# Gate logits taken from eight more columns of the value and output products

## The chip, the cores and the metric

The kernel runs on one core of a Trainium2 chip. The metric is the device time in microseconds, as the median of three runs.

## The reference

The input x has shape (16, 256, 256): 16 batches of 256 tokens with 256 features. Attention with 16 heads of 16 features, a residual and a layer norm give x1; a mixture of 8 experts (top 2 of 8, a fixed capacity for each expert), a residual and a second layer norm follow.

```python
q, k, v = (proj(w_q), proj(w_k), proj(w_v))            # x @ w.T, by heads
probs = softmax((q @ k.T) * SCALE)
y  = x + (probs @ v) @ w_o.T
x1 = layernorm(y)                                      # (y - mean) / sqrt(var + eps)
gates = softmax(x1 @ gating_w)                         # 4096 tokens x 8 experts
topk_w, topk_idx = top_k(gates, 2)
norm_w = topk_w / (sum(topk_w) + 1e-8)
# each token goes to its two experts, if they have room (position < capacity)
out = layernorm(x1 + sum of norm_w * (relu(x1 @ w1 + b1) @ w2 + b2))
```

## The kernel before

Matrices are split into a high and a low part, and each product is three matmuls (high·high, high·low, low·high). The attention stage is a timetable of turns: a batch enters every eight turns, and in each turn every engine does its part for whatever batch is due there. A turn holds one pair of heads of the scores of one batch (for the maximum, on VectorE) and one pair of the shifted scores of another (for the exponential, on ScalarE); projections, transposes, the output product, layer norm and routing are laid into the turns by the constants `XT` to `LIST`. After layer norm x1 is transposed (`X1T`), split, and multiplied with the gate matrix, which is repeated to 128 columns (`LG`); the two largest logits, the position in the expert's list and the list entry follow (`CH`, `POS`, `LIST`). When all list entries are written, the expert stage begins: it gathers rows by list and runs both layers expert by expert. Eight PSUM banks are shared; a semaphore ahead of each product says that its bank was read out.

Of the kernel before, what the change touches and what calls it, by code (L numbers as in the profile page):

```python
# [24 lines left out]
P = 128  # L25
# [3 lines left out]
GW = 128  # L29
# [11 lines left out]
def build(nc, x_d, wq_d, wk_d, wv_d, wo_d, gw_d, w1_d, b1_d, w2_d, b2_d, out_d):  # L41
# [34 lines left out]
    with top:  # L76
# [11 lines left out]
        gathered = [sem(f"gathered{c}") for c in range(NC)]  # L88

# [25 lines left out]
def attention(nc, g):  # L115
# [9 lines left out]
    XB, SB, VB = 7, 3, 3  # L125
# [3 lines left out]
    with ctx:  # L129
# [9 lines left out]
        wT_hi = sb("wT_hi", [P, 4, DK, D], F32R)  # L139
        wT_lo = sb("wT_lo", [P, 4, DK, D], F32R)  # L140
        b1_raw = sb("b1_raw", [NE * FT, P])
        gate_raw = sb("gate_raw", [P, DK, NE])
        gate_hi = sb("gate_hi", [P, DK, GW // NE, NE], F32R)
        gate_lo = sb("gate_lo", [P, DK, GW // NE, NE], F32R)
# [31 lines left out]
        x1T_f = sb("x1T_f", [P, DK, S])  # L176
        x1T_hi = sb("x1T_hi", [P, DK, S], F32R)
        x1T_lo = sb("x1T_lo", [P, DK, S], F32R)
# [54 lines left out]
        x1T_ready, x1T_copied, x1T_hi_done, x1T_lo_done = sem("x1T_ready"), sem("x1T_copied"), sem("x1T_hi_done"), sem("x1T_lo_done")  # L233
        lg_ready, mx_done, ix_done, ixf_done, hot_done = sem("lg_ready"), sem("mx_done"), sem("ix_done"), sem("ixf_done"), sem("hot_done")
# [14 lines left out]
        UT, AT, O, LN, X1, X1T, LG, CH, POS, LIST = 35, 37, 38, 41, 45, 46, 49, 52, 54, 58  # L249
        LAST = 8 * (NB - 1) + LIST + 2  # L250
        TAIL, LTAIL = NB - 2, NB - 4
# [12 lines left out]

        def by_feature(t, w, c):

            return t[:, w, c].rearrange("p (x r h) -> p x h r", h=HH // 2, r=R) if w < 2 else t[:, w, c]
# [12 lines left out]
        def _(sp):  # L280
# [16 lines left out]
            for turn in range(LAST + 1):  # L297
                n = due(turn, -14, NB)
                if n is not None:
                    if n >= XB:  # L300
                        sp.wait_ge(y_done, n - XB + 1)
                    load_x(n)
# [9 lines left out]
                n = due(turn, X1T, NB)  # L312
# [39 lines left out]
        def _(pool):  # L352
# [19 lines left out]
            pool.wait_ge(consts_ready, 6)  # L372

            def entries(m):
                e, s, it = ex[m % 2], slot[m % 2], item[m % 4]
                pool.wait_ge(ex_done, m + 1)
# [55 lines left out]
            for turn in range(LAST + 1):  # L432
                m = due(turn, LN + 1, NB)
                if m is not None:
                    pool.wait_ge(mv_done, m + 1)
                    pool.wait_ge(x1_done, m)
                    nc.gpsimd.tensor_scalar(veps[:, :], mv[:, :, 1], EPS, None, ALU.add).then_inc(veps_done, 1)
# [6 lines left out]
                n = due(turn, XT, NB)  # L444
                if n is not None:
                    pool.wait_ge(xT_copied, n + 1)
                    if n >= 2:
                        pool.wait_ge(v_ready, n - 1)
                    nc.gpsimd.tensor_copy(xT_hi[n % 2][:, :, :], xT_f[:, :, :]).then_inc(xT_hi_done, 1)
                n = due(turn, XT + 1, NB)  # L450
                if n is not None:
                    pool.wait_ge(xT_hi_done, n + 1)
                    nc.gpsimd.tensor_tensor(xT_lo[n % 2][:, :, :], xT_f[:, :, :], xT_hi[n % 2][:, :, :].bitcast(F32),
                                            ALU.subtract).then_inc(xT_lo_done, 1)
                m = due(turn, X1T, TAIL)
                if m is not None:
                    pool.wait_ge(x1T_copied, m + 1)
                    pool.wait_ge(lg_ready, m)
                    nc.gpsimd.tensor_copy(x1T_hi[:, :, :], x1T_f[:, :, :]).then_inc(x1T_hi_done, 1)
                m = due(turn, X1T + 1, TAIL)  # L460
                if m is not None:
                    pool.wait_ge(x1T_hi_done, m + 1)
                    nc.gpsimd.tensor_tensor(x1T_lo[:, :, :], x1T_f[:, :, :], x1T_hi[:, :, :].bitcast(F32),
                                            ALU.subtract).then_inc(x1T_lo_done, 1)
# [15 lines left out]
        def _(act):  # L480
# [5 lines left out]
            for w in range(4):  # L486
# [4 lines left out]
                if w == 0:  # L491
                    xT_copy(0)
            act.wait_ge(b1T_ready, 1)
            nc.scalar.activation(b1T[:, :], banks[0][:, 0:NE * FT], ACT.Copy).then_inc(b1T_done, 1)
            act.wait_ge(gate_loaded, 16)
            nc.scalar.activation(gate_hi[:, :, :, :], gate_raw[:, :, :].unsqueeze(2).to_broadcast([P, DK, GW // NE, NE]),
                                 ACT.Copy).then_inc(gate_done, 1)
# [12 lines left out]
            for turn in range(LAST + 1):  # L510
                p = pair_of(turn, ST0, NB)
# [7 lines left out]
                m = due(turn, CH + 1, NB)  # L519
                if m is not None:  # L520
                    act.wait_ge(dmx_done, m + 1)
                    if m >= 2:
                        act.wait_ge(weight_done, m - 1)
                    nc.scalar.activation(ex[m % 2][:, :, :], dmx[:, :, :], ACT.Exp).then_inc(ex_done, 1)
                n = due(turn, V + 1, NB)
                if n is not None:
                    act.wait_ge(v_ready, n + 1)
                    if n >= VB:
                        act.wait_ge(pv_ready, QUADS * (n - VB + 1))
                    for c in range(QC):  # L530
                        dst = v_aug[n % VB][:, c, :, 0:R].rearrange("p (h y) r -> p y h r", y=4)
                        src = banks[BB][:, c * D:c * D + D].rearrange("p (y h r) -> p y h r", y=4, r=R)
                        ins = nc.scalar.activation(dst, src, ACT.Copy)
                    ins.then_inc(v_done, 1)
# [7 lines left out]
                if m is not None:  # L542
                    act.wait_ge(shift_done, m + 1)
                    if m >= 2:
                        act.wait_ge(x1T_ready, m - 1)
# [6 lines left out]
                if m is not None:  # L552
                    act.wait_ge(aT_ready, m + 1)
                    act.wait_ge(o_ready, m)
                    nc.scalar.activation(aT_hi[:, :, :], bank(BA, a=DK), ACT.Copy).then_inc(aT_hi_done, 1)
                m = due(turn, X1T, NB)
                if m is not None:
                    act.wait_ge(x1T_ready, m + 1)
                    act.wait_ge(x1T_lo_done, m)
                    if m < TAIL:  # L560
                        nc.scalar.activation(x1T_f[:, :, :], bank(BB, a=DK), ACT.Copy).then_inc(x1T_copied, 1)
                    else:
                        act.wait_ge(lg_ready, m)
                        nc.scalar.activation(x1T_hi[:, :, :], bank(BB, a=DK), ACT.Copy).then_inc(x1T_hi_done, 1)
# [27 lines left out]
        def _(dve):  # L592
            nc.vector.memset(ones_f[:, :, :], 1.0).then_inc(ones_ready, 1)
            for w in range(4):
                dve.wait_ge(wT_hi_done, w + 1)
                for c in range(DK):
# [4 lines left out]
            nc.vector.tensor_tensor(gate_lo[:, :, :, :], gate_raw[:, :, :].unsqueeze(2).to_broadcast([P, DK, GW // NE, NE]),  # L601
                                    gate_hi[:, :, :, :].bitcast(F32), ALU.subtract).then_inc(gate_done, 1)
            for i in range(VB):
                nc.vector.memset(v_aug[i][:, :, :, R:2 * R], 1.0).then_inc(v_ones, 1)
            dve.wait_ge(consts_ready, 6)
# [6 lines left out]
            def heads_out(m):  # L612
                dve.wait_ge(uT_ready, m + 1)
                dve.wait_ge(attn_done, m)
                for c in range(QC):
                    sums = banks[(BA, BB)[c]].rearrange("p (u r) -> p u r", r=32)[:, :, R]
                    nc.vector.reciprocal(rec[:, c, :], sums).then_inc(rec_done, 1)
                dve.wait_ge(aT_ready, m)
                for c in range(QC):
                    dve.wait_ge(rec_done, QC * m + c + 1)  # L620
                    dst = attn[:, c, :].rearrange("p (y h r) -> p h y r", y=4, r=R)
                    src = banks[(BA, BB)[c]].rearrange("p (h y r) -> p h y r", y=4, r=32)[:, :, :, 0:R]
                    rc = rec[:, c, :].rearrange("p (h y) -> p h y", y=4).unsqueeze(3).to_broadcast([P, 4, 4, R])
                    ins = nc.vector.tensor_tensor(dst, src, rc, ALU.mult)
                ins.then_inc(attn_done, 1)

            def largest(m):
                lg = banks[BA].rearrange("p (c e) -> p c e", e=GW)
                dve.wait_ge(lg_ready, m + 1)
                dve.wait_ge(dmx_done, m)  # L630
                for c in range(QC):
                    ins = nc.vector.max(mx[:, c, :], lg[:, c, 0:NE])
# [3 lines left out]
                for c in range(QC):  # L636
                    ins = nc.vector.max_index(ix[:, c, :], mx[:, c, :], lg[:, c, 0:NE])
                ins.then_inc(ix_done, 1)

            def chosen(m):  # L640
                dve.wait_ge(mx_done, m + 1)
                dve.wait_ge(ex_done, m)
# [34 lines left out]
            def last_entries(m):  # L677
                e, it = ex[m % 2], item[m % 4]
                dve.wait_ge(ex_done, m + 1)
# [26 lines left out]
            for turn in range(LAST + 1):  # L706
                p = pair_of(turn, S0, NB)
# [29 lines left out]
                if m is not None:  # L737
                    for c in range(QC):
                        dve.wait_ge(y_done, m + 1)
                        nc.vector.bn_stats(stats[:, c, :], y[:, c, :]).then_inc(stats_done, 1)  # L740
                    dve.wait_ge(shift_done, m)
                    for c in range(QC):
# [3 lines left out]
                m = due(turn, UT, NB)  # L746
                if m is not None:
                    heads_out(m)
# [594 lines left out]
```

## Time and profile before

| | |
|---|---|
| time, median of 3 runs | 961.98 us (956.89 to 962.9) |
| the profiled execution | 960.6 us, its span 958.9 us |
| mean granted TensorE clock | 0.938 |
| TensorE busy (matmuls) | 837.7 us, 87% of the span |
| VectorE, ScalarE, GpSimd busy | 559.4, 460.2, 425.3 us |
| attention stage, up to the expert stage's first transposes | about 0 to 441 us |

The second part of the page cuts the span into 40 slices of 24 us and gives the busy share of each in tenths:

```profile
PE 4578999999999987724999999999999999999960
DVE 3356676677777775452455455555555555555425
ACT 3036665666666666422344344443444434444326
POOL 2000225555656655654244444444444444444235
PEclk9569998999999999956999999999999999999985
```

PE is TensorE, DVE VectorE, ACT ScalarE and POOL GpSimd; PEclk is the granted clock in tenths of full speed. The attention stage fills the first slices, the dip in slices 16 to 19 is its tail, and the expert stage follows.

### The profile page before, as it was taken

What the parts mean: (1) busy time and instruction counts of PE and PEld (TensorE: products, weight loads), DVE (VectorE), ACT (ScalarE), POOL (GpSimd) and SP (SyncE); (2) the same over time, 40 slices, a digit from 0 to 9 for tenths busy, and PEclk for the clock granted to TensorE, in tenths of its full rate; (3) what the DMA queues carried; (4) which work ended last, traced back from release to release, by engine and by line L of the source; (5) the groups of instructions that cost most, each with busy time, mean ns of one, the idle gap of its engine ahead of it and who ended that gap; (6) DMA issues with size and microseconds to landing.
All of it is one profiled execution on the core that took longest, in us unless ns stands there. A gap on an engine that the chain in (4) does not pass through costs nothing.

```text
span 958.9 us, 19517 instructions
## 1 busy us (share of the span) xinstructions
PE 837.7 (87%) x7441; PEld 753.1 (79%) x7441; DVE 559.4 (58%) x1175; ACT 460.2 (48%) x851; POOL 425.3 (44%) x602
## 2 busy tenths in 40 slices
PE   4578999999999987724999999999999999999960
PEld 4466676767767765524999999999999999999960
DVE  3356676677777775452455455555555555555425
ACT  3036665666666666422344344443444434444326
POOL 2000225555656655654244444444444444444235
PEclk9569998999999999956999999999999999999985
DMA  5765677587775452604325225252252522522238
GB/s 125 100 89 81 116 124 109 85 121 112 109 117 90 92 114 67 200 23 123 90 45 132 46 45 133 45 133 45 45 133 44 133 45 44 133 44 45 24 47 336
DMA packets 68680, 90.77 MB, mean 95 GB/s; under 512 B 10444, under 2 KB 53612, under 8 KB 68460
## 3 DMA queue, kind: packets, MB, share of 16 engines
q1 hardware_dynamic: 51180, 68.47, 33.7%
q0 software_dynamic: 17408, 21.05, 13.7%
q8 instruction: 60, 0.98, 0.5%
q14 instruction: 32, 0.26, 0.1%
HBM read 37.87 MB, written 25.84 MB: 66 GB/s over the span
## 4 chain that ended last, share of the span: by engine, by line
PE 49%; ACT 2%; DMA 1%; POOL 1%; DVE 1%; issue 0%; ACTq 0%; SPq 0%; DVEq 0%; POOLq 0%
PE wide L1259 8%; PE wide L1261 8%; PE wide L1260 8%; PE bank L1281 8%; PE bank L1280 8%; PE bank L1282 8%; PE bank L1242 2%; ACT acc_sb L1168 2%; POOL acc_rows L1096 0%; DMA acc_rows<-o_w,stack 0%; DMA acc_sb<-acc_rows 0%; ACT h L1147 0%; DVE h_hi L1199 0%; DVE stats L1226 0%; DVE g_lo L1189 0%
## 5 line engine op out<-in xcount | busy, mean ns | idle before, releaser
L1096 POOL DMA_INDIRECT acc_rows<-o_w,stack x80 | 139.5, 1743 | 243.2 <-ACT o_w L1160 230.8
L713 DVE TENSOR_REDUCE negm<-wide 128x4 f32<-128x1024 f32 x128 | 156.0, 1221 | 67.1 <-PE wide L842 66.9
L1259 PE MATMUL wide<-g_hi,stack 128*128 128x256 f32 x640 | 186.2, 291 | 3.4 <-DVE g_lo L1189 3.4
L1261 PE MATMUL wide<-g_hi,stack 128*128 128x256 f32 x640 | 182.7, 286 | 0.0
L1260 PE MATMUL wide<-g_lo,stack 128*128 128x256 f32 x640 | 182.7, 285 | 0.0
L1280 PE MATMUL bank<-stack,h_hi 128*128 128x256 f32 x640 | 181.1, 283 | 0.0
L1281 PE MATMUL bank<-stack,h_hi 128*128 128x256 f32 x640 | 181.1, 283 | 0.0
L1282 PE MATMUL bank<-stack,h_lo 128*128 128x256 f32 x640 | 181.1, 283 | 0.0
L1147 ACT ACTIVATE h<-wide,b1T 128x256 f32<-128x256 f32 x320 | 133.3, 471 | 73.4 <-DVE h_hi L1199 31.6
L517 ACT ACTIVATE probs<-wide 128x1024 f32<-128x1024 f32 x128 | 130.9, 1024 | 77.0 <-PE wide L860 74.5
L1160 ACT ACTIVATE o_w<-o_b,stack 128x256 f32<-128x256 f32 x80 | 36.5, 502 | 200.7 <-DVE o_b L1218 196.8
L1259 PEld LDWEIGHTS wide<-g_hi,stack 128*128 128x128 f32 x640 | 124.6, 195 | 4.0 <-DVE g_lo L1189 4.0
L1260 PEld LDWEIGHTS wide<-g_lo,stack 128*128 128x128 f32 x640 | 124.8, 195 | 0.0
L1261 PEld LDWEIGHTS wide<-g_hi,stack 128*128 128x128 f32 x640 | 124.4, 194 | 0.0
L1280 PEld LDWEIGHTS bank<-stack,h_hi 128*128 128x128 f32 x640 | 122.9, 192 | 0.0
L1281 PEld LDWEIGHTS bank<-stack,h_hi 128*128 128x128 f32 x640 | 122.9, 192 | 0.0
L1282 PEld LDWEIGHTS bank<-stack,h_lo 128*128 128x128 f32 x640 | 122.9, 192 | 0.0
L1201 DVE TENSOR_TENSOR h_lo<-h,h_hi 128x512 fp32r<-128x512 f32 x160 | 111.4, 697 | 5.5
L1218 DVE TENSOR_TENSOR o_b<-bank,b_all 128x256 f32<-128x256 f32 x78 | 29.5, 419 | 114.3 <-PE bank L1282 114.3
L1085 POOL DMA_INDIRECT stack<-x_rows,stack x78 | 82.5, 1058 | 24.1 <-issue 23.5
L842 PE MATMUL wide<-stack 48*128 48x256 f32 x512 | 67.3, 345 | 25.7 <-DVE negm L713 11.2
L1199 DVE CAST h_hi<-h 128x512 fp32r<-128x512 f32 x160 | 71.0, 444 | 31.7 <-ACT h L1147 29.4
(169 smaller groups left out, 1479.6 us busy)
## 6 DMA issues: line engine op xcount, KB each, us to landing
stack<-qk SPq DMA_DIRECT2D x96, 256.0 KB, 7.7
w_raw<-in_L_ffn_w SPq DMA_DIRECT2D x16, 1024.0 KB, 5.9
x_sb<-in_L_attn_x SPq DMA_DIRECT2D x16, 256.0 KB, 8.4
x_rows<-x SPq DMA_DIRECT2D x16, 256.0 KB, 4.0
acc_rows<-x SPq DMA_DIRECT2D x16, 256.0 KB, 4.7
acc_sb<-acc_rows SPq DMA_DIRECT2D x8, 512.0 KB, 7.2
out<-acc_sb SPq DMA_DIRECT2D x8, 512.0 KB, 2.7
x_rows<-zrow SPq DMA_DIRECT2D x1, 1280.0 KB, 13.2
```

The costliest lines, as they stand in the source:

```text
L517: nc.scalar.activation(probs[:, i % 4].rearrange("p x c t -> p x (c t)"), shifted_banks(i)[:, :, :], ACT.Exp, scale=SCALE).then_inc(exp_do ...
L713: nc.vector.tensor_reduce(negm[n % 2][:, :, :, u].rearrange("p c x -> p x c"), score_banks(PAIRS * n + u)[:, :, :].rearrange("p x (c t) -> ...
L1085: nc.gpsimd.indirect_dma_start(out=rows[c][:, r, :], out_offset=None, in_=x1_d, in_offset=bass.IndirectOffsetOnAxis(ap=lists[:, e, QC * c ...
L1096: nc.gpsimd.indirect_dma_start(out=acc_d, out_offset=bass.IndirectOffsetOnAxis(ap=lists[:, e, QC * c + r, 0:1], axis=0), in_=o_w[c][:, r, ...
L1147: ins = nc.scalar.activation(h[m % 2][:, i, :], bank(BZ[m], a=2)[:, i, :], ACT.Relu, bias=b1T[:, col:col + 1] if isinstance(col, int) else ...
L1201: nc.vector.tensor_tensor(h_lo[HBUF[c]][:, t, :], h[m % 2][:, :, :], h_hi[HBUF[c]][:, t, :].bitcast(F32), ALU.subtract).then_inc(h_lo_done, 1)
L1259: nc.tensor.matmul(out, w1_hi[:, k, f], G_hi[:, k, :], start=(k == 0), stop=False)
L1260: nc.tensor.matmul(out, w1_hi[:, k, f], G_lo[:, k, :], start=False, stop=False)
L1261: ins = nc.tensor.matmul(out, w1_lo[:, k, f], G_hi[:, k, :], start=False, stop=(k == DK - 1))
L1280: nc.tensor.matmul(out, H_hi[:, f, rs], w2_hi[:, f, :], start=(f == 0), stop=False)
L1281: nc.tensor.matmul(out, H_hi[:, f, rs], w2_lo[:, f, :], start=False, stop=False)
L1282: ins = nc.tensor.matmul(out, H_lo[:, f, rs], w2_hi[:, f, :], start=False, stop=(f == FT - 1))
```

## The change

The logits are linear in x1, and x1 is y less its mean, times a factor of its own row. So x1 @ gate = rstd · (y @ gate − mean · sum(gate)), and y @ gate = x @ gate + attn @ (w_o.T @ gate). The change appends the eight gate columns to the transposed w_v, and the eight columns of w_o.T @ gate, worked out once at the start, to the transposed w_o: the V and O products are 264 columns wide in place of 256. ScalarE copies the x part out with V (`zx`), VectorE adds the two parts (`zy`) and takes off mean · sum(gate) (`lg`); the factor rstd comes in as the scale of the exponential. The transposes of x1, their copies and splits, and the gate products go. V and O each put one half into a bank of its own, in two turns; the timetable is set anew, with routing eight turns earlier.

```diff
-GW = 128
+    XB, SB, VB, ZB = 7, 3, 3, 6
+        wT_hi = sb("wT_hi", [P, 4, DK, D + NE], F32R)
+        wT_lo = sb("wT_lo", [P, 4, DK, D + NE], F32R)
...
-        UT, AT, O, LN, X1, X1T, LG, CH, POS, LIST = 35, 37, 38, 41, 45, 46, 49, 52, 54, 58
+        UT, AT, O, LN, LG, CH, EX, X1, POS, LIST = 35, 37, 38, 40, 41, 42, 45, 46, 46, 50
+        HALVES = (BA, BB)
...
 # GpSimd
-                    nc.gpsimd.tensor_copy(x1T_hi[:, :, :], x1T_f[:, :, :]).then_inc(x1T_hi_done, 1)
-                    nc.gpsimd.tensor_tensor(x1T_lo[:, :, :], x1T_f[:, :, :], x1T_hi[:, :, :].bitcast(F32),
-                                            ALU.subtract).then_inc(x1T_lo_done, 1)
 # ScalarE
-                    nc.scalar.activation(ex[m % 2][:, :, :], dmx[:, :, :], ACT.Exp).then_inc(ex_done, 1)
+                        nc.scalar.activation(ex[m % 2][:, c, :], dmx[:, c, :], ACT.Exp, scale=rstd[:, c:c + 1]).then_inc(ex_done, 1)
+                        nc.scalar.activation(zx[n % ZB][:, c, :], banks[HALVES[c]][:, D:D + NE], ACT.Copy).then_inc(v_done, 1)
-                        nc.scalar.activation(x1T_f[:, :, :], bank(BB, a=DK), ACT.Copy).then_inc(x1T_copied, 1)
 # VectorE
+                    nc.vector.scalar_tensor_tensor(lg[:, c, :], neg_sum[:, :], mv[:, c, 0:1], zy[:, c, :],
+                                                   ALU.mult, ALU.add).then_inc(lg_done, 1)
-                    nc.vector.tensor_tensor(y[:, :, :], bank(BA, a=QC), x_sb[m % XB][:, :, :], ALU.add).then_inc(y_done, 1)
+                    for c in range(QC):
+                        dve.wait_ge(o_ready, QC * m + c + 1)
+                        nc.vector.tensor_tensor(y[:, c, :], banks[HALVES[c]][:, 0:D], x_sb[m % XB][:, c, :], ALU.add)
+                        nc.vector.tensor_tensor(zy[:, c, :], banks[HALVES[c]][:, D:D + NE], zx[m % ZB][:, c, :], ALU.add).then_inc(y_done, 1)
 # TensorE
-                return product(banks[bk][:, c * D:c * D + D], split_pairs(
+                return product(banks[bk][:, 0:D + NE], split_pairs(
-                    transpose4(BB, x1[m % 2]).then_inc(x1T_ready, 1)
-                    by_row_tile(BB, xT_hi[n % 2], xT_lo[n % 2], 2, 0)
-                    by_row_tile(BB, xT_hi[n % 2], xT_lo[n % 2], 2, 1).then_inc(v_ready, 1)
...
+                for c in range(QC):
+                    n = due(turn, V + c, NB)
...
+                        by_row_tile(HALVES[c], xT_hi[n % 2], xT_lo[n % 2], 2, c).then_inc(v_ready, 1)
+                for c in range(QC):
+                    m = due(turn, O + c, NB)
...
+                        by_row_tile(HALVES[c], aT_hi, aT_lo, 3, c).then_inc(o_ready, 1)
-                        ins = product(banks[BA][:, c * GW:c * GW + GW], split_pairs(
-                            lambda i: x1T_hi[:, i, c * P:c * P + P], lambda i: x1T_lo[:, i, c * P:c * P + P],
-                            lambda i: gate_hi[:, i, :, :].rearrange("p t e -> p (t e)"),
-                            lambda i: gate_lo[:, i, :, :].rearrange("p t e -> p (t e)")))
```

## Rows read from the trace of the kernel before

**Rows 1.** 48 us: busy PE, PEld, DVE, ACT, POOL, clock; and one tile's operation.

```profile
216.00:264.00 48.00, 45.55 (x468) 35.38 (x468) 34.76 (x84) 29.98 (x47) 29.08 (x74) 1.00 0.74 111
...
L459 POOL CAST x1T_hi<-x1T_f x2: 609/610/612, 229.7 to 251.9; 128x512 fp32r<-128x512 f32 x2
```

**Rows 2.** Timeline of TensorE (start us, busy us), around one gate product.

```profile
250.00 0.66 PE L813 MATMUL bank<-ident,x 128*128 128x128 f32 x4
...
259.31 0.33 PE L804 MATMUL bank<-gate_hi,x1T_hi 128*128 128x128 f32 x1
...
260.13 0.51 PE L842 MATMUL wide<-stack 48*128 48x256 f32 x4
```

**Rows 3.** Timeline of VectorE in the tail, the last batch's statistics and choice.

```profile
408.59 0.74 DVE L740 BATCH_NORM_STATS2 stats<-y 128x6 f32<-128x256 f32 x2
...
409.26 0.30 DVE L744 BATCH_NORM_AGGREGATE mv<-stats 128x2 f32<-128x6 f32 x2
...
418.35 0.15 DVE L643 TENSOR_TENSOR dmx<-mx 128x16 f32<-128x16 f32 x1
```

More of the change, by code:

```diff
@@ L88, in build @@
         gathered = [sem(f"gathered{c}") for c in range(NC)]
+        added = [sem(f"added{c}") for c in range(NC)]
         stack = [sb(f"stack{i}", [P, H // 2, 2, S], F32R) for i in range(3)]
@@ L175, in attention @@
         x1 = [sb(f"x1{i}", [P, QC, D]) for i in range(2)]
-        x1T_f = sb("x1T_f", [P, DK, S])
-        x1T_hi = sb("x1T_hi", [P, DK, S], F32R)
-        x1T_lo = sb("x1T_lo", [P, DK, S], F32R)
+        zx = [sb(f"zx{i}", [P, QC, NE]) for i in range(ZB)]
+        zy = sb("zy", [P, QC, NE])
+        lg = sb("lg", [P, QC, NE])
         mx = sb("mx", [P, QC, NE])
@@ L263, in from_bank, with gate_columns @@
             return t.rearrange("p (x h r) -> p x h r", h=HH // 2, r=R) if w < 2 else t
+        def gate_columns(t, w):
+            return t[:, w, :, D:D + NE]
         def by_feature(t, w, c):
-            return t[:, w, c].rearrange("p (x r h) -> p x h r", h=HH // 2, r=R) if w < 2 else t[:, w, c]
+            t = t[:, w, c, 0:D]
+            return t.rearrange("p (x r h) -> p x h r", h=HH // 2, r=R) if w < 2 else t
         def score_banks(i):
@@ L300, in _ @@
                     if n >= XB:
-                        sp.wait_ge(y_done, n - XB + 1)
+                        sp.wait_ge(y_done, QC * (n - XB + 1))
                     load_x(n)
@@ L311, in _ @@
                                          src[PAIRS * x:PAIRS * (x + 1), :].bitcast(F32)).then_inc(shift_in, 16)
-                n = due(turn, X1T, NB)
+                n = due(turn, X1 + 1, NB)
                 if n is not None:
@@ L371, in _ @@
             nc.gpsimd.memset(seen[0][:, :], 0.0).then_inc(consts_ready, 1)
-            pool.wait_ge(consts_ready, 6)
+            nc.gpsimd.memset(neg_ones[:, :], -1.0).then_inc(consts_ready, 1)
+            pool.wait_ge(consts_ready, 7)
             def entries(m):
                 e, s, it = ex[m % 2], slot[m % 2], item[m % 4]
-                pool.wait_ge(ex_done, m + 1)
+                pool.wait_ge(ex_done, QC * (m + 1))
                 pool.wait_ge(den_done, m)
@@ L432, in _ @@
             for turn in range(LAST + 1):
+                n = due(turn, XT, NB)
+                if n is not None:
+                    pool.wait_ge(xT_copied, n + 1)
+                    if n >= 2:
+                        pool.wait_ge(v_ready, QC * (n - 1))
+                    nc.gpsimd.tensor_copy(xT_hi[n % 2][:, :, :], xT_f[:, :, :]).then_inc(xT_hi_done, 1)
+                n = due(turn, XT + 1, NB)
+                if n is not None:
+                    pool.wait_ge(xT_hi_done, n + 1)
+                    nc.gpsimd.tensor_tensor(xT_lo[n % 2][:, :, :], xT_f[:, :, :], xT_hi[n % 2][:, :, :].bitcast(F32),
+                                            ALU.subtract).then_inc(xT_lo_done, 1)
                 m = due(turn, LN + 1, NB)
@@ L436, in _ @@
                     pool.wait_ge(x1_done, m)
+                    pool.wait_ge(ex_done, QC * m)
                     nc.gpsimd.tensor_scalar(veps[:, :], mv[:, :, 1], EPS, None, ALU.add).then_inc(veps_done, 1)
@@ L492, in _ @@
                     xT_copy(0)
-            act.wait_ge(b1T_ready, 1)
-            nc.scalar.activation(b1T[:, :], banks[0][:, 0:NE * FT], ACT.Copy).then_inc(b1T_done, 1)
             act.wait_ge(gate_loaded, 16)
-            nc.scalar.activation(gate_hi[:, :, :, :], gate_raw[:, :, :].unsqueeze(2).to_broadcast([P, DK, GW // NE, NE]),
-                                 ACT.Copy).then_inc(gate_done, 1)
+            nc.scalar.activation(gate_columns(wT_hi, 2), gate_raw[:, :, :], ACT.Copy).then_inc(gate_done, 1)
             def qk_hi(n, w, ready, done):
@@ L510, in _ @@
             for turn in range(LAST + 1):
+                if turn == K + 2:
+                    act.wait_ge(b1T_ready, 1)
+                    nc.scalar.activation(b1T[:, :], banks[0][:, 0:NE * FT], ACT.Copy).then_inc(b1T_done, 1)
+                    act.wait_ge(wog_ready, 1)
+                    nc.scalar.activation(gate_columns(wT_hi, 3), banks[3][:, 0:DK * NE].rearrange("p (c e) -> p c e", e=NE),
+                                         ACT.Copy).then_inc(wog_hi_done, 1)
+                    nc.scalar.activation(neg_sum[:, :], banks[3][:, DK * NE:DK * NE + NE], ACT.Copy).then_inc(neg_sum_done, 1)
                 p = pair_of(turn, ST0, NB)
@@ L518, in _ @@
                                          scale=SCALE).then_inc(exp_done, 1)
-                m = due(turn, CH + 1, NB)
+                m = due(turn, EX, NB)
                 if m is not None:
                     act.wait_ge(dmx_done, m + 1)
+                    act.wait_ge(rstd_done, m + 1)
                     if m >= 2:
                         act.wait_ge(weight_done, m - 1)
-                    nc.scalar.activation(ex[m % 2][:, :, :], dmx[:, :, :], ACT.Exp).then_inc(ex_done, 1)
[L525 to L529, printed above, removed]
-                    for c in range(QC):
+                    for c in range(QC):
+                        nc.scalar.activation(ex[m % 2][:, c, :], dmx[:, c, :], ACT.Exp, scale=rstd[:, c:c + 1]).then_inc(ex_done, 1)
+                for c in range(QC):
+                    n = due(turn, V + 1 + c, NB)
+                    if n is not None:
+                        act.wait_ge(v_ready, QC * n + c + 1)
+                        if n >= VB:
+                            act.wait_ge(pv_ready, QUADS * (n - VB + 1))
+                        if n >= ZB:
+                            act.wait_ge(y_done, QC * (n - ZB) + c + 1)
                         dst = v_aug[n % VB][:, c, :, 0:R].rearrange("p (h y) r -> p y h r", y=4)
-                        src = banks[BB][:, c * D:c * D + D].rearrange("p (y h r) -> p y h r", y=4, r=R)
-                        ins = nc.scalar.activation(dst, src, ACT.Copy)
-                    ins.then_inc(v_done, 1)
+                        src = banks[HALVES[c]][:, 0:D].rearrange("p (y h r) -> p y h r", y=4, r=R)
+                        nc.scalar.activation(dst, src, ACT.Copy)
+                        nc.scalar.activation(zx[n % ZB][:, c, :], banks[HALVES[c]][:, D:D + NE], ACT.Copy).then_inc(v_done, 1)
                 n = due(turn, MT, NB)
@@ L553, in _ @@
                     act.wait_ge(aT_ready, m + 1)
-                    act.wait_ge(o_ready, m)
+                    act.wait_ge(o_ready, QC * m)
                     nc.scalar.activation(aT_hi[:, :, :], bank(BA, a=DK), ACT.Copy).then_inc(aT_hi_done, 1)
[L556 to L560, printed above, removed]
-                        nc.scalar.activation(x1T_f[:, :, :], bank(BB, a=DK), ACT.Copy).then_inc(x1T_copied, 1)
-                    else:
-                        act.wait_ge(lg_ready, m)
-                        nc.scalar.activation(x1T_hi[:, :, :], bank(BB, a=DK), ACT.Copy).then_inc(x1T_hi_done, 1)
                 m = due(turn, PV0 + 2, NB)
@@ L600, in _ @@
             dve.wait_ge(gate_done, 1)
-            nc.vector.tensor_tensor(gate_lo[:, :, :, :], gate_raw[:, :, :].unsqueeze(2).to_broadcast([P, DK, GW // NE, NE]),
-                                    gate_hi[:, :, :, :].bitcast(F32), ALU.subtract).then_inc(gate_done, 1)
+            nc.vector.tensor_tensor(gate_columns(wT_lo, 2), gate_raw[:, :, :], gate_columns(wT_hi, 2).bitcast(F32),
+                                    ALU.subtract).then_inc(gate_done, 1)
             for i in range(VB):
                 nc.vector.memset(v_aug[i][:, :, :, R:2 * R], 1.0).then_inc(v_ones, 1)
-            dve.wait_ge(consts_ready, 6)
+            dve.wait_ge(consts_ready, 7)
             def qk_lo(n, w, hi_done, lo_done):
@@ L610, in qk_lo, with heads_out @@
                                         qk[n % 2][:, :, QK_HI[w], :].bitcast(F32), ALU.subtract).then_inc(lo_done, 1)
-            def heads_out(m):
+            def heads_out(m, c):
+                sums = banks[HALVES[1 - c]].rearrange("p (u r) -> p u r", r=32)[:, :, R]
                 dve.wait_ge(uT_ready, m + 1)
-                dve.wait_ge(attn_done, m)
-                for c in range(QC):
[L616 to L625, printed above, removed]
@@ L627, in largest @@
-            def largest(m):
-                lg = banks[BA].rearrange("p (c e) -> p c e", e=GW)
-                dve.wait_ge(lg_ready, m + 1)
+                dve.wait_ge(attn_done, QC * m)
+                nc.vector.reciprocal(rec[:, c, :], sums).then_inc(rec_done, 1)
+                dve.wait_ge(aT_ready, m)
+                dve.wait_ge(rec_done, QC * m + c + 1)
+                dst = attn[:, c, :].rearrange("p (y h r) -> p h y r", y=4, r=R)
+                src = banks[HALVES[1 - c]].rearrange("p (h y r) -> p h y r", y=4, r=32)[:, :, :, 0:R]
@@ new lines, in heads_out, with largest @@
+                rc = rec[:, c, :].rearrange("p (h y) -> p h y", y=4).unsqueeze(3).to_broadcast([P, 4, 4, R])
+                nc.vector.tensor_tensor(dst, src, rc, ALU.mult).then_inc(attn_done, 1)
+            def largest(m):
+                dve.wait_ge(mv_done, m + 1)
+                dve.wait_ge(y_done, QC * (m + 1))
+                dve.wait_ge(ix_done, m)
+                if m == 0:
+                    dve.wait_ge(neg_sum_done, 1)
+                for c in range(QC):
+                    nc.vector.scalar_tensor_tensor(lg[:, c, :], neg_sum[:, :], mv[:, c, 0:1], zy[:, c, :],
+                                                   ALU.mult, ALU.add).then_inc(lg_done, 1)
@@ L630, in largest @@
                 dve.wait_ge(dmx_done, m)
                 for c in range(QC):
-                    ins = nc.vector.max(mx[:, c, :], lg[:, c, 0:NE])
+                    dve.wait_ge(lg_done, QC * m + c + 1)
+                    ins = nc.vector.max(mx[:, c, :], lg[:, c, :])
                 ins.then_inc(mx_done, 1)
@@ L636, in largest @@
                 for c in range(QC):
-                    ins = nc.vector.max_index(ix[:, c, :], mx[:, c, :], lg[:, c, 0:NE])
+                    ins = nc.vector.max_index(ix[:, c, :], mx[:, c, :], lg[:, c, :])
                 ins.then_inc(ix_done, 1)
@@ L706, in _ @@
             for turn in range(LAST + 1):
+                if turn == K + 2:
+                    dve.wait_ge(wog_hi_done, 1)
+                    dve.wait_ge(neg_sum_done, 1)
+                    nc.vector.tensor_tensor(gate_columns(wT_lo, 3), banks[3][:, 0:DK * NE].rearrange("p (c e) -> p c e", e=NE),
+                                            gate_columns(wT_hi, 3).bitcast(F32), ALU.subtract).then_inc(wog_lo_done, 1)
                 p = pair_of(turn, S0, NB)
@@ L738, in _ @@
                     for c in range(QC):
-                        dve.wait_ge(y_done, m + 1)
+                        dve.wait_ge(y_done, QC * m + c + 1)
                         nc.vector.bn_stats(stats[:, c, :], y[:, c, :]).then_inc(stats_done, 1)
                     dve.wait_ge(shift_done, m)
+                    dve.wait_ge(lg_done, QC * m)
                     for c in range(QC):
@@ L745, in _ @@
                     ins.then_inc(mv_done, 1)
-                m = due(turn, UT, NB)
-                if m is not None:
-                    heads_out(m)
+                for c in range(QC):
+                    m = due(turn, UT + c, NB)
+                    if m is not None:
+                        heads_out(m, c)
                 m = due(turn, AT, NB)
@@ L755, in _ @@
                 if m is not None:
-                    dve.wait_ge(o_ready, m + 1)
                     dve.wait_ge(x_loaded[m % XB], 16 * (m // XB + 1))
                     dve.wait_ge(x1_done, m)
-                    nc.vector.tensor_tensor(y[:, :, :], bank(BA, a=QC), x_sb[m % XB][:, :, :], ALU.add).then_inc(y_done, 1)
-                m = due(turn, X1T, NB)
-                if m is not None and m >= TAIL:
-                    dve.wait_ge(x1T_hi_done, m + 1)
-                    nc.vector.tensor_tensor(x1T_lo[:, :, :], bank(BB, a=DK), x1T_hi[:, :, :].bitcast(F32),
-                                            ALU.subtract).then_inc(x1T_lo_done, 1)
-                m = due(turn, LG + 1, NB)
+                    dve.wait_ge(v_done, QC * (m + 1))
+                    dve.wait_ge(lg_done, QC * m)
+                    for c in range(QC):
+                        dve.wait_ge(o_ready, QC * m + c + 1)
+                        nc.vector.tensor_tensor(y[:, c, :], banks[HALVES[c]][:, 0:D], x_sb[m % XB][:, c, :], ALU.add)
+                        nc.vector.tensor_tensor(zy[:, c, :], banks[HALVES[c]][:, D:D + NE], zx[m % ZB][:, c, :], ALU.add).then_inc(y_done, 1)
+                m = due(turn, LG, NB)
                 if m is not None:
@@ L797, in _ @@
                     ins.then_inc(xT_ready, 1)
-            pe.wait_ge(b1_loaded, 16)
-            nc.tensor.transpose(banks[0][:, 0:NE * FT], b1_raw[:, :], ident[0:NE * FT, 0:NE * FT]).then_inc(b1T_ready, 1)
             def product(out, pairs):
@@ L836, in scores @@
                     pe.wait_ge(wT_lo_done, 4)
+                    pe.wait_ge(wog_lo_done, 1)
+                    pe.wait_ge(neg_sum_done, 1)
                 pe.wait_ge(max_done, max(i - 1, 0) if i < ALONE else i)
@@ L866, in pv @@
                 if t == 0:
-                    pe.wait_ge(v_done, n + 1)
+                    pe.wait_ge(v_done, QC * (n + 1))
                     if n < VB:
@@ L889, in _ @@
                     pe.wait_ge(max_done, PAIRS * (n + 1))
-                    pe.wait_ge(v_done, min(n + 2, NB))
+                    pe.wait_ge(v_done, QC * min(n + 2, NB))
                     if n >= 2:
-                        pe.wait_ge(attn_done, n - 1)
-                    if n >= 4:
-                        pe.wait_ge(x1T_copied, n - 3)
+                        pe.wait_ge(attn_done, QC * (n - 2) + 1)
+                    if n >= 3:
+                        pe.wait_ge(y_done, QC * (n - 2))
                     for c in range(QC):
@@ L901, in _ @@
                     pe.wait_ge(u_done, 2 * m + 2)
-                    pe.wait_ge(y_done, m)
-                    pe.wait_ge(v_done, min(m + 4, NB))
+                    pe.wait_ge(y_done, QC * m)
+                    pe.wait_ge(v_done, QC * min(m + 4, NB))
                     pe.wait_ge(mT_lo_done, min(m + 2, NB))
-                    if m >= 2:
-                        pe.wait_ge(x1T_copied, m - 1)
-                    if m >= 2:
-                        pe.wait_ge(ix_done, m - 1)
                     for c in range(QC):
                         for t in range(QUADS):
-                            ins = nc.tensor.transpose(banks[(BA, BB)[c]][:, t * P:t * P + P],
+                            ins = nc.tensor.transpose(banks[HALVES[1 - c]][:, t * P:t * P + P],
                                                       u_sb[:, t, c * P:c * P + P], ident[:, :])
@@ L915, in _ @@
                 if m is not None:
-                    pe.wait_ge(attn_done, m + 1)
+                    pe.wait_ge(attn_done, QC * (m + 1))
                     transpose4(BA, attn).then_inc(aT_ready, 1)
-                m = due(turn, X1T, NB)
-                if m is not None:
-                    pe.wait_ge(x1_done, m + 1)
-                    pe.wait_ge(mT_lo_done, min(m + 4, NB))
-                    pe.wait_ge(v_done, min(m + 5, NB))
-                    pe.wait_ge(attn_done, min(m + 2, NB))
-                    pe.wait_ge(x1T_lo_done, m)
-                    transpose4(BB, x1[m % 2]).then_inc(x1T_ready, 1)
                 for t in range(QUADS):
@@ L932, in _ @@
                     pe.wait_ge(seen_done, m + 1)
-                    pe.wait_ge(k_lo_done, min(m + 7, NB))
+                    pe.wait_ge(k_lo_done, min(m + 6, NB))
                     pe.wait_ge(slot_done, m)
@@ L949, in _ @@
                     by_feature_tile(1, n).then_inc(k_ready, 1)
-                n = due(turn, V, NB)
-                if n is not None:
-                    if n >= 2:
-                        pe.wait_ge(mT_lo_done, n - 1)
-                    if n >= 4:
-                        pe.wait_ge(attn_done, n - 3)
-                    if n >= 5:
-                        pe.wait_ge(x1T_copied, n - 4)
-                    pe.wait_ge(wT_lo_done, 3)
-                    by_row_tile(BB, xT_hi[n % 2], xT_lo[n % 2], 2, 0)
-                    by_row_tile(BB, xT_hi[n % 2], xT_lo[n % 2], 2, 1).then_inc(v_ready, 1)
@@ L961, in _ @@
-                m = due(turn, O, NB)
-                if m is not None:
-                    pe.wait_ge(aT_lo_done, m + 1)
-                    by_row_tile(BA, aT_hi, aT_lo, 3, 0)
-                m = due(turn, O + 1, NB)
-                if m is not None:
-                    by_row_tile(BA, aT_hi, aT_lo, 3, 1).then_inc(o_ready, 1)
-                for c in range(QC):
-                    m = due(turn, LG + c, NB)
+                if turn == K + 1:
+                    pe.wait_ge(b1_loaded, 16)
+                    nc.tensor.transpose(banks[0][:, 0:NE * FT], b1_raw[:, :], ident[0:NE * FT, 0:NE * FT]).then_inc(b1T_ready, 1)
+                    pe.wait_ge(gate_loaded, 16)
+                    pe.wait_ge(consts_ready, 7)
+                    for c in range(DK):
+                        for r in range(QC):
+                            nc.tensor.matmul(banks[3][:, c * NE:c * NE + NE], w_raw[:, 3, r, c * P:c * P + P], gate_raw[:, r, :],
+                                             start=(r == 0), stop=(r == QC - 1))
+                    for r in range(DK):
+                        ins = nc.tensor.matmul(banks[3][:, DK * NE:DK * NE + NE], neg_ones[:, :], gate_raw[:, r, :],
+                                               start=(r == 0), stop=(r == DK - 1))
+                    ins.then_inc(wog_ready, 1)
@@ new lines, in _ @@
+                for c in range(QC):
+                    n = due(turn, V + c, NB)
+                    if n is not None:
+                        if n >= 1:
+                            pe.wait_ge(v_done, QC * (n - 1) + c + 1)
+                        if c == 1 and n >= 2:
+                            pe.wait_ge(mT_lo_done, n - 1)
+                        if n >= 4:
+                            pe.wait_ge(y_done, QC * (n - 4) + c + 1)
+                        if c == 0:
+                            pe.wait_ge(wT_lo_done, 3)
+                            pe.wait_ge(gate_done, 2)
+                        by_row_tile(HALVES[c], xT_hi[n % 2], xT_lo[n % 2], 2, c).then_inc(v_ready, 1)
@@ L970, in _ @@
+                for c in range(QC):
+                    m = due(turn, O + c, NB)
                     if m is not None:
                         if c == 0:
-                            pe.wait_ge(x1T_lo_done, m + 1)
-                            pe.wait_ge(y_done, min(m + 2, NB))
-                            pe.wait_ge(ix_done, m)
-                            if m == 0:
-                                pe.wait_ge(gate_done, 2)
-                        ins = product(banks[BA][:, c * GW:c * GW + GW], split_pairs(
-                            lambda i: x1T_hi[:, i, c * P:c * P + P], lambda i: x1T_lo[:, i, c * P:c * P + P],
-                            lambda i: gate_hi[:, i, :, :].rearrange("p t e -> p (t e)"),
-                            lambda i: gate_lo[:, i, :, :].rearrange("p t e -> p (t e)")))
@@ L981, in _ @@
-                        if c == QC - 1:
-                            ins.then_inc(lg_ready, 1)
+                            pe.wait_ge(aT_lo_done, m + 1)
+                            pe.wait_ge(wog_lo_done, 1)
+                        else:
+                            pe.wait_ge(mT_lo_done, min(m + 3, NB))
+                        by_row_tile(HALVES[c], aT_hi, aT_lo, 3, c).then_inc(o_ready, 1)
                 n = due(turn, XT, NB)
@@ L987, in _ @@
                         pe.wait_ge(k_lo_done, n)
-                    if n >= 7:
-                        pe.wait_ge(slot_done, n - 6)
+                    if n >= 6:
+                        pe.wait_ge(slot_done, n - 5)
                     transpose4(BC, x_sb[n % XB]).then_inc(xT_ready, 1)
@@ L1043, in experts @@
         eo_ready, ob_done, ow_done = sem("eo_ready"), sem("ob_done"), sem("ow_done")
-        added = [sem(f"added{c}") for c in range(NC)]
+        added = g["added"]
         BZ, BO, BT = (0, 1, 2, 3), (4, 5), (6, 7)
```

36 lines of the change are left out of this document (7 added, 29 removed).

## The prediction

> In the attention stage TensorE sets the pace: in a 48 us stretch it is busy for 45.55 us, VectorE for 34.76 and ScalarE for 29.98, at a granted clock of 1.00 [rows 1]. One batch enters every 22.2 us (229.7 to 251.9 us) [rows 1]. Its eight turns carry score, maximum, exponential and value work, into which the rest is fitted.
>
> The change removes from each batch the four transposes of x1, 0.66 us, and two gate products; the six matmuls of one take 0.82 us from their start to the next work (259.31 to 260.13) [rows 2]. That is 0.66 + 2 x 0.82 = 2.3 us. It adds eight columns to 24 matmuls, 192 columns where the two products had 1536; at their rate that is an estimate of 0.2 us. Net 2.1 us of TensorE a batch, about 34 us over 16 batches, and it lies on the limiting engine. GpSimd's and ScalarE's work on x1T goes too. VectorE gains about five small operations; its 34.76 of 48 us are 16 us a batch, some 17 after, in a period of 20. So the single score bank's wait for VectorE will show more often, and I expect about 27 of the 34 us to arrive.
>
> In the tail the last batch's logits no longer wait for normalisation, transposes, splits and products. Mean and variance end at 409.56, but the subtraction after the top-k search starts only at 418.35 [rows 3]: 8.8 us, in place of which come two small vector operations and the search. I count 8 us of that. The constants for the gate columns at the start cost about 1 us.
>
> Sum: 962 - 27 - 8 + 1 = 928 us.
>
> The strongest way to a slower time: the V and O products now share both banks with the transposes, and a missed turn in this rotation puts a wait of 3 us into every batch, which outweighs the 2.1 us and ends near 972 us.
>
> I predict 928 us, 912 to 946. Chances: faster by over 1% 0.93, within 1% 0.04, slower by over 1% 0.03.

## The result, and the profile after

The changed kernel takes 974.92 us (median of 10 runs, 972.54 to 979.31) where the kernel before took 962.3 us (median of 10): 1.0142 times as long, with a 95% interval of 1.012 to 1.0164. It is slower.

TensorE does have less to do: 829.0 us of matmuls (7,197 of them) against 837.7 us (7,441). But where [rows 1] showed it busy for 45.55 of 48 us at a clock of 1.00, it is now busy for 40.89 at 0.93 (columns as in [rows 1]):

```profile
216.00:264.00 48.00, 40.89 (x399) 30.73 (x398) 35.70 (x83) 28.16 (x47) 21.64 (x54) 0.93 0.61 101
```

Of what answers to [rows 2], the transposes of x1 and the gate products are gone; the wider V and O matmuls of 264 columns start 0.12 us after one another (413.42, 413.55, 413.67 us in the timeline), as those of 256 columns did (251.43, 251.55, 251.67 us before). For [rows 3], the timeline of VectorE at the last batch:

```profile
429.12 0.74 DVE L745 BATCH_NORM_STATS2 stats<-y 128x6 f32<-128x256 f32 x2
429.79 0.30 DVE L750 BATCH_NORM_AGGREGATE mv<-stats 128x2 f32<-128x6 f32 x2
...
431.24 0.15 DVE L643 TENSOR_TENSOR dmx<-mx 128x16 f32<-128x16 f32 x1
```

Statistics to choice now take 1.2 us (430.09 to 431.24) in place of 8.8. So the tail did gain, and the loss lies before it. Two operations cut the span into stages: the split of a batch's row maxima (`mT_lo`, once a batch, first and last start in the trace) and the expert stage's first transposes. Before:

```profile
L731 DVE TENSOR_TENSOR mT_lo<-bank,mT_hi x16: 402/412/413, 52.0 to 372.2; 16x256 fp32r<-16x256 f32 x16
...
L1242 PE MATMUL bank<-ident,stack x160: 270/272/448, 440.8 to 898.1; 128*128 128x128 f32 x160
```

After:

```profile
L736 DVE TENSOR_TENSOR mT_lo<-bank,mT_hi x16: 402/411/414, 52.1 to 395.6; 16x256 fp32r<-16x256 f32 x16
...
L1237 PE MATMUL bank<-ident,stack x160: 270/272/445, 456.7 to 914.2; 128*128 128x128 f32 x160
```

| us | before | after | difference |
|---|---|---|---|
| first `mT_lo` | 52.0 | 52.1 | 0.1 |
| 15 batches, to the last `mT_lo` | 320.2 | 343.5 | +23.3 |
| tail, to the first transposes of the experts | 68.6 | 61.1 | -7.5 |
| the rest | 518.1 | 518.3 | +0.2 |

All of the loss is in the stretch of 15 batches; in its middle a batch now takes 24.0 us in place of 22.2. What TensorE waited for there, from the waits of the first 470 us (what waited, on what: us in total, times, longest). Before:

```profile
PE wide L842 <- DVE negm L713: 11.2, 18, 2.6
...
PE wide L842 <- DMA stack<-qk: 4.7, 4, 2.2
```

After:

```profile
PE wide L847 <- DMA stack<-qk: 38.3, 13, 3.9
...
PE wide L847 <- DVE negm L718: 11.1, 10, 2.6
```

The wait for VectorE is what it was. New is that the first scores of a batch wait for the six loads that bring its Q and K into the stack: 38.3 us in place of 4.7.

### The profile page after: what moved, and what is told of

Read it like the earlier page. It is cut to its first block, busy times and chain, and to the rows that moved or that the text cites. A ratio compares the mean times of both kernels' runs of the same rounds, so it can differ in the third digit from the quotient of the medians.

```text
span 975.0 us, 19139 instructions
## 1 busy us (share of the span) xinstructions
PE 829.0 (85%) x7197; PEld 739.8 (76%) x7197; DVE 578.6 (59%) x1254; ACT 460.0 (47%) x885; POOL 400.4 (41%) x575
## 3 DMA queue, kind: packets, MB, share of 16 engines
q0 software_dynamic: 17408, 21.05, 13.4%
## 4 chain that ended last, share of the span: by engine, by line
PE 49%; ACT 2%; DMA 1%; POOL 1%; DVE 1%; issue 0%; ACTq 0%; SPq 0%; DVEq 0%; POOLq 0%
PE wide L1254 8%; PE wide L1256 8%; PE wide L1255 8%; PE bank L1276 8%; PE bank L1275 8%; PE bank L1277 8%; PE bank L1237 2%; ACT acc_sb L1163 2%; POOL acc_rows L1091 0%; DMA acc_rows<-o_w,stack 0%; DMA acc_sb<-acc_rows 0%; ACT h L1142 0%; DVE stats L1221 0%; DVE g_lo L1184 0%; POOL rstd L1107 0%
## 5 line engine op out<-in xcount | busy, mean ns | idle before, releaser
L847 PE MATMUL wide<-stack 48*128 48x256 f32 x512 | 69.3, 353 | 56.8 <-DMA stack<-qk 38.3
L847 PEld LDWEIGHTS wide<-stack 48*128 48x128 f32 x512 | 42.0, 204 | 87.9 <-DMA stack<-qk 44.7
L445 POOL CAST xT_hi<-xT_f 128x512 fp32r<-128x512 f32 x16 | 9.8, 611 | 205.3 <-ACT xT_f L482 205.3
```

Of the source, the lines that this page charges most:

```text
L847: ins = nc.tensor.matmul(out[:, x, c * S:c * S + S], st[k, u, 0, c * P:c * P + P], st[k, u, 1, :], start=True, stop=True, tile_position=(H ...
```

## Why the loads come late: the timeline

The sync queue issues these loads, and takes its work in program order. After, its timeline of one batch (start us, us):

```profile
240.99 0.36 SPq L321 DMA_DIRECT2D x_rows<-x  x1
241.39 0.47 SPq L322 DMA_DIRECT2D acc_rows<-x  x1
241.97 0.64 SPq L336 DMA_DIRECT2D stack<-qk  x1
...
246.95 0.62 SPq L338 DMA_DIRECT2D stack<-qk  x1
```

and what VectorE and ScalarE did ahead of it (timelines of these engines, after):

```profile
237.61 0.68 DVE L605 TENSOR_TENSOR qk<-bank,qk 128x512 fp32r<-128x512 f32 x1
...
239.88 1.08 ACT L553 ACTIVATE x<-y,shift,rstd 128x256 f32<-128x256 f32 x2
```

The low part of K ends at 238.29 us, and with that the loads have all they need. Ahead of them in the queue stand the two stores of x1, and x1 ends only at 240.96 us. So the loads go out 3.7 us after K, behind 512 KB of stores. Before, x1 was made one turn earlier (`X1` 45, now 46), and its stores stood one turn ahead of the loads (turn 46, against `ST_IN`, 7 modulo 8); now both fall on turn 47, and the stores come first in the program. There the low part of K ended at 249.76 us and x1 at 249.95, so that x1 held the queue for only 0.2 us:

```profile
249.97 0.37 SPq L315 DMA_DIRECT2D x_rows<-x  x1
250.38 0.47 SPq L316 DMA_DIRECT2D acc_rows<-x  x1
250.97 0.64 SPq L330 DMA_DIRECT2D stack<-qk  x1
```

The price of the wait is more than its length. TensorE after, at the first scores of a batch (timeline: start, busy us, and in brackets the idle time and what ended it):

```profile
232.06 0.51 PE L847 MATMUL wide<-stack 48*128 48x256 f32 x4 [3.26 <-DMA stack<-qk]
...
233.85 0.41 PE L807 MATMUL bank<-xT_hi,wT_hi 128*128 128x256 f32 x1
234.07 0.41 PE L807 MATMUL bank<-xT_lo,wT_hi 128*128 128x256 f32 x1
```

and the same kernel in stretches of 4 us (the granted clock stands third from the end):

```profile
228.00:232.00 4.00, 0.79 (x16) 0.22 (x8) 1.28 (x4) 0.60 (x1) 2.92 (x7) 1.00 0.86 121
232.00:236.00 4.00, 3.94 (x24) 3.42 (x24) 2.23 (x4) 1.28 (x2) 2.45 (x3) 0.57 0.02 1
236.00:240.00 4.00, 3.74 (x45) 2.62 (x46) 3.20 (x4) 3.53 (x7) 0.00 (x0) 1.00 0.08 12
```

After a stretch with 0.79 us of work in 4, the granted clock is 0.57, close to the lower of its two levels, and the K product of the next batch, which lies just there, runs with 0.21 us from matmul to matmul in place of 0.12. That makes the next batch's loads later still. The loop closes: first scores at 232.06, low part of K at 238.29 (6.2 us), loads out at 241.97 (3.7 us), and 14 us to the next first scores, in all 24 us.

## The experiments

All times stand beside the kernel before on the same chip.

**The changed kernel with the stores of x1 behind the loads** (e1). The block with `X1 + 1` is moved behind the one with `ST_IN`:

```diff
-                n = due(turn, X1 + 1, NB)
-                if n is not None:
-                    sp.wait_ge(x1_done, n + 1)
-                    sp.dma_start(x1_v[n], ...)
-                    sp.dma_start(acc_v[n], ...)
                 n = due(turn, ST_IN, NB)
                 ...
+                n = due(turn, X1 + 1, NB)
+                if n is not None:
+                    sp.wait_ge(x1_done, n + 1)
+                    sp.dma_start(x1_v[n], ...)
+                    sp.dma_start(acc_v[n], ...)
```

> The changed kernel with one difference: on the sync queue the two stores of x1 stand behind the six loads of the stack, not ahead of them. Theory A (held loads): in the changed kernel the loads of a batch are ready at 238.3 us, when VectorE has ended the low part of K, but are issued from 241.97 us, because the queue first waits for x1, which ScalarE ends at 240.96 us; TensorE then waits for the stack in most batches (38.3 us at the first scores). Issued 3.6 us earlier, and without the 512 KB of the stores ahead of them, they no longer hold TensorE: the wait falls under 8 us, the period of a batch from 24.0 us to 20 or 21, the time to 920 to 938 us. Rival B (the load on VectorE, the 264 columns, or the rotation of the two banks set the pace): the wait for the stack goes over to another wait, the period stays above 22.5 us and the time at 955 us or more. Rival C (the loop from the first scores through K and 14 us of transfer back to the scores is the floor, the order of issue matters little): period 22 to 23 us, 948 to 962 us.

Measured: 935.64 us against 960.65, ratio 0.9722 (0.9648 to 0.9796). Waits of the first 470 us:

```profile
PE wide L847 <- DVE negm L718: 11.1, 10, 2.8
...
PE wide L847 <- DMA stack<-qk: 5.6, 5, 2.8
```

Sync queue, the starts of two batches:

```profile
218.89 0.64 SPq L331 DMA_DIRECT2D stack<-qk  x1
...
224.47 0.93 SPq L337 DMA_DIRECT2D x_rows<-x  x1
...
238.34 0.63 SPq L331 DMA_DIRECT2D stack<-qk  x1
```

The loads go out 0.7 us after K (218.18), a batch takes 19.45 us here (20.3 on average over the 15), and the K product is back at 0.12 us a matmul. One move in the order of a queue turns a loss of 13 us into a gain of 25. Rival B falls, and so does the floor of 22 to 23 us of rival C. A floor is near all the same: by an estimate the loop now takes 4.9 us from the first scores to the low part of K, 0.7 to the loads and about 13.8 to the next first scores (117.45 to 131.29 us, one of the few batches that still waited), 19.4 us together, as long as the period. TensorE, VectorE and the clock (windows):

```profile
216.00:264.00 48.00, 46.46 (x492) 34.33 (x490) 43.28 (x97) 35.03 (x57) 24.53 (x57) 1.00 0.70 119
```

**The kernel before with the same move** (e2), with `X1T` in place of `X1 + 1` in the diff above.

> The kernel before with the same difference alone: the stores of x1 behind the loads of the stack. There x1 is ready before the loads are (store issued 249.97 us, loads 250.97, low part of K ended at 249.76), and TensorE waits for the stack only 4.7 us in 288. Theory A: it gains little, 952 to 961 us, so that what the first kernel of this call gains over it is the gain of the gate columns themselves, some 20 to 35 us. Rival C: here too the loads ahead shorten the loop, 930 to 945 us, and most of what the first kernel gains is that of the order, not of the gate columns.

Measured: 960.1 us against 960.65, ratio 1.0015 (0.9977 to 1.0053): nothing. But the edit did not do what was expected of it. In the kernel before the stores belong to turn 46 of a batch (6 modulo 8) and the loads to a turn that is 7 modulo 8, so the two blocks never fall due in the same turn, and to exchange them in the program changes the order of no two issues. The sync queue's timeline of this run shows the stores ahead of the loads as before:

```profile
249.27 0.44 SPq L331 DMA_DIRECT2D x_rows<-x  x1
...
250.34 0.64 SPq L325 DMA_DIRECT2D stack<-qk  x1
```

So this run is the kernel before once more. It decides neither theory A nor rival C, and how much of the 25 us of the first experiment belongs to the gate columns, and how much to loads that go ahead of the stores, is not shown. What the record has is the wait: over the first 470 us of the kernel before TensorE waited for these loads 4.7 us, 2.2 of them at 50 us, in the start, so it can be argued that most of the 25 us is not the order's.

**The kernel before, with its stores, and so its loads, held** (e3):

```diff
+                    if n < TAIL:
+                        sp.wait_ge(x1T_copied, n + 1)
                     sp.wait_ge(x1_done, n + 1)
```

> The kernel before, with the queue waiting ahead of the stores of x1 also for ScalarE's copy of the transposed x1 (for all but the last two batches), which ends at 251.83 us where the stores went out at 249.97: the loads behind them go out about 1.9 us later, and nothing else is changed. Theory A: the loop that the loads close has almost no slack, so the period grows from 22.2 us to 23 or 24 and the time to 973 to 992 us, with more waits for the stack at the first scores. Rival B: the loads have slack in the kernel before, the time stays within 5 us of it.

Measured: 970.62 us against 960.65, ratio 1.0107 (1.0039 to 1.0175), just under the range of theory A. The loads went out 2.8 us after K (225.68, 228.44 us), not 1.2, and the wait for the stack doubled:

```profile
PE wide L844 <- DMA stack<-qk: 9.8, 8, 2.4
```

Theory A had the period in the middle grow; it stayed near 22 us, with four waits of 0.4 to 1.3 us for the stack between 150 and 270 us. The loss came at the end: the last two periods took 22.7 and 23.8 us in place of 19.8 and 18.7. There TensorE waited for the loads of the last batch, and the granted clock fell (timeline, and a stretch of 4 us):

```profile
352.53 0.79 PE L844 MATMUL wide<-stack 48*128 48x256 f32 x4 [2.43 <-DMA stack<-qk]
...
352.00:356.00 4.00, 3.10 (x19) 2.17 (x20) 2.10 (x6) 1.37 (x3) 3.09 (x4) 0.57 0.01 1
```

From 352 to 372 us the mean clock was 0.68 and from 372 to 392 us 0.80, where the kernel before had 1.00. So the loop of the loads took a delay of 1.6 us under some 22 us of TensorE work without a longer period, and lost where it met a wait of 2.4 us and the clock with it.

**The changed kernel with the stores behind, but the wait for x1 left ahead of the loads** (e4):

```diff
+                n = due(turn, X1 + 1, NB)
+                if n is not None:
+                    sp.wait_ge(x1_done, n + 1)
                 n = due(turn, ST_IN, NB)
```

> The changed kernel with the stores of x1 behind the loads of the stack, but with the queue's wait for x1 left ahead of the loads: the loads are held as in the changed kernel, only the 512 KB of the stores do not go ahead of them. With stores and wait ahead a batch took 24.0 us and the loads went out 3.7 us after the low part of K; with both behind 19.5 us and 0.7 us. If the wait is the whole cause, the period stays at 23 to 24 us and the time at 965 to 976 us. If the transfers ahead are the whole cause, the period is 19.5 to 20 us and the time 934 to 942 us. If both count, each with its part of the loop (wait 2.7 us, transfers the rest), the period is about 22 us, the time 948 to 962 us.

Measured: 954.27 us (948.19 to 960.83) against 962.54, ratio 0.9885 (0.9811 to 0.9959). The loads go out 2.7 us after K, and most periods are 21.0 us. The wait for the stack lies between the others:

```profile
PE wide L850 <- DMA stack<-qk: 21.2, 12, 2.9
```

Both parts count, about alike: from 975 to 954 us by taking the stores from ahead of the loads, from 954 to 936 by taking the wait away too. The runs spread over 13 us, so the split is rough.

The stores' part is not their traffic alone. One batch of this run, its first load and the first scores that waited for the loads (timelines of the sync queue and of TensorE):

```profile
225.76 0.64 SPq L334 DMA_DIRECT2D stack<-qk  x1
...
239.23 0.51 PE L850 MATMUL wide<-stack 48*128 48x256 f32 x4 [1.67 <-DMA stack<-qk]
```

From the first load to the first scores it is 13.5 us here, and 14.1 in the changed kernel (217.96 to 232.06 us); over eight waiting batches of each the means are 13.4 and 14.1 us. So of the 3.0 us by which the period fell (24.0 to 21.0) the 512 KB ahead account for some 0.8. Another 1.0 is the queue's own time to issue the two stores (loads 2.7 us after K in place of 3.7), and the rest goes with K, whose low part ends 4.9 to 5.1 us after the first scores in five of these eight batches, in place of about 6.2.

## Why the prediction was wrong

The prediction was 928 us (912 to 946), faster with a chance of 0.93; the kernel takes 974.9.

The main cause of the slowdown is the order of one DMA queue in the new timetable. The stores of x1 moved into the same turn as the loads of Q and K for the scores and stand ahead of them, and x1 is made a turn later. The loads, ready at 238.29 us, went out at 241.97, behind 512 KB of stores, and TensorE waited 38.3 us for them in place of 4.7. With the stores behind the loads, and nothing else changed, the changed kernel took 935.6 us, 2.8% less than the kernel before. With the queue's wait for x1 kept ahead of the loads and only the stores moved behind it took 954.3 us. No run gave the kernel before an order with the loads ahead of the stores, so how much of the 25 us between 935.6 and the kernel before is the gate columns' own stays open; TensorE waited for these loads only 4.7 us there.

Point by point:

- **"It lies on the limiting engine."** This is the step that failed: 2.1 us less work of TensorE was to shorten each batch from 22.2 to about 20 us, and a batch took 24.0. TensorE did set the pace before, but a second loop ran almost as long beside it: first scores, K, its low part, the loads, back to the next first scores. By an estimate it took 5.3 + 1.2 + 13.6 to 14.5 us, 20 to 21 us, in the kernel before (the last term from the run with the loads held back, where the first scores waited for them); in the changed kernel it took 6.2 + 3.7 + 14.1 us, the whole of the 24.0. Delaying its loads by some 1.6 us in the kernel before cost 10 us (the interval is 4 to 17). The sum took work off TensorE and took for granted that all else stayed where it was, though the diff moved the step that makes x1 and the stores with it.
- **The strongest way to slower: a missed turn costs 3 us in every batch.** The price of a wait was right (3.26 us at one batch, 38.3 us over 13 waits), the place was not: not the rotation of the two banks, but the queue of the transfers. That its 972 us lies near 974.9 is in part luck: it set 3 us against 2.1, a loss of 0.9 us a batch, and the batches lost 1.6 (23.3 us over 15). 0.03 was far too little for it.
- **TensorE's gain of 2.1 us a batch, some 27 us.** In the changed kernel with the stores behind the loads, nine batches in the middle took 20.5 us each in place of 22.3, 1.8 us less, not far from 2.1; as the kernel before has its stores ahead, the 1.8 us are not shown to be the columns' alone. Over the 15 batches from first to last split of the maxima it is 15.4 us (304.8 against 320.2): the first four periods gain 0.4 us together, where no gate work stands beside them yet, and the last two lose 1.7. "Times 16" was the wrong count.
- **The tail, 8 us.** Right: 7.5 us less from the last split of the maxima to the experts' first transposes (61.1 against 68.6).
- **The start, 1 us.** 0.1 us: the first split of the maxima starts at 52.1 in place of 52.0 us. Other runs had it between 51.4 and 53.0 us, so a cost of this size cannot be read from it.
- **VectorE, 17 us a batch after.** 35.70 of 48 us make 17.9 in a period of 24.0. It did not become the limit; the wait of the scores for it is 11.1 us, as before 11.2.

With the stores moved, 935.6 us lies inside the range, and in the profiles the stages add up to it: 15.4 us less in the 15 batches, 8.1 in the tail (60.5 against 68.6), 0.8 more at the start, together 22.7 us, where the two spans (958.9 and 936.5) lie 22.4 us apart.

## What to carry to other kernels

A change to a timetable has to be read on the DMA queues too: list, for each queue, what each issue waits for and what stands ahead of it, before and after. An issue that waits holds all that stands behind it in program order, so put loads that the next stage needs ahead of stores that nobody needs soon. Two blocks that fall due in different turns keep their order when they are exchanged in the program; look at the queue's timeline to see whether an edit moved anything. When the engine that sets the pace is relieved, look for the next longest loop and how much slack it had; here that was, by the estimate above, 1 to 2 us in 22.

## What the runs showed of the hardware

- A wait can cost the clock too. After a wait of 3.26 us in the changed kernel TensorE was granted 0.57 for the next 4 us, and a turn of scores and the K product took 3.84 us (232.06 to 235.90); in the changed kernel with the stores behind the loads it took 2.63 us (213.18 to 215.81). The mean granted clock over 48 us was 0.93, and 1.00 with the stores behind. The length of the wait alone does not settle it: with the queue's wait for x1 kept and only the stores moved, first scores that had waited 1.73 us (131.40) were followed by a clock of 1.00 from 132 to 136 us, and ones that had waited 1.77 us (194.55) by 0.65 from 195 to 199 us.
- Transfers ahead of a load delay it a little by themselves: from the first of the six loads to the scores that wait for them it was 14.1 us with the 512 KB of the stores ahead and 13.4 without (means of eight batches). The 21 us that the kernel gained when the stores alone were moved behind also hold the queue's time to issue them, 1.0 us a batch, and the earlier K. The Trainium skill says, under "DMA: Bandwidth & Descriptors", section "Issuing engines are not separate DMA queues", that DMAs of all issuing engines run on the same 16 DMA engines and interleave; by that, giving the stores to another engine's queue would take away the wait but not all of the traffic. No run here tried that.
- A small VectorE operation can take as long as a large one on GpSimd. The two operations that take mean · sum(gate) off the logits, 128x8 elements each, last 1.22 us in the middle of the attention stage and 0.36 us in the tail (the changed kernel, timelines of VectorE and GpSimd):

```profile
246.59 1.29 POOL L449 TENSOR_TENSOR xT_lo<-xT_f,xT_hi 128x512 fp32r<-128x512 f32 x1
246.82 1.22 DVE L627 SCALAR_TENSOR_TENSOR lg<-neg_sum,mv,zy 128x8 f32<-128x8 f32 x2
...
418.53 0.36 DVE L627 SCALAR_TENSOR_TENSOR lg<-neg_sum,mv,zy 128x8 f32<-128x8 f32 x2
```

  In the middle the pair ends 0.16 us after GpSimd's subtraction does (248.04 and 247.88 us); in the tail only operations on 128x2 elements run on GpSimd. So it is in all 16 batches: the eleven pairs that start within such a subtraction take 1.06 to 1.23 us, the five that come after the last of them 0.35 or 0.36 us. The Trainium skill, "SBUF — State Buffer", section "SBUF: two separate sides", says that a VectorE operation with two inputs in SBUF and a GpSimd operation that reads SBUF share a pair of ports, and that whichever starts first holds it for the whole instruction; the trace agrees with that (1.22 against 0.36 us), but no run moved the operations apart.
